# One block per quad of values in the first attention, two places for copied values, and key parts stored in three transfers

## What was changed

In the first attention the eight products of a quad with the values are issued in one block after one head of scores, not in two halves after two heads, and the projections, the transposed maxima and several steps of VectorE and ScalarE move by one to four places in the loop over k. The copied values have two places by the parity of the batch, in both attentions, and one semaphore for each place counts both transfers out of it. The parts of the keys are laid out in DRAM by term first, and are stored by three transfers, each of which reads one part several times, instead of six.

```diff
--- before.py
+++ after.py
@@ -41,7 +41,7 @@
 TOP = 1e30
 
 
-QK_OUT, MX_OUT, OS_FIRST, OS_LAST = 1, 5, 11, 3
+QK_OUT, MX_OUT, OS_FIRST, OS_LAST = 3, 6, 11, 4
 
 
 TERMS = ((0, 0), (1, 0), (2, 0), (0, 1), (1, 1), (0, 2))
@@ -91,10 +91,10 @@
         self.n0 = NB if before else 0
         if before:
             self.ldc, self.sp, self.mrow = before.ldc, before.sp, before.mrow
-            self.den, self.num, self.rT = before.den, before.num, before.rT
+            self.sent, self.rT = before.sent, before.rT
         else:
             self.ldc, self.sp, self.mrow = slots("ldc", U), slots("sp", 2), slots("mrow", 2)
-            self.den, self.num, self.rT = (one(w) for w in ("den", "num", "rT"))
+            self.sent, self.rT = slots("sent", 2), one("rT")
         if self.first:
             self.kp, self.yb = one("kp"), one("yb")
 
@@ -180,15 +180,16 @@
 def keys_stored(e, w, A, M, b):
 
     w.wait_ge(A.keys, 4 * (b + 1))
-    rows = M["keys_d"][b].rearrange("(i k) (g t) -> i g k t", k=8, g=8)
-    for k in range(6):
-        e.dma_start(rows[:, :, k, :], M["KW"][b % 2][:, TERMS[k][1], :]).then_inc(A.kept[b % 2], 16)
+    rows = M["keys_d"][b].rearrange("k i (g t) -> (i g) k t", g=8)
+    for j, lo, hi in ((0, 0, 3), (1, 3, 5), (2, 5, 6)):
+        part = M["KW"][b % 2][:, j, :].unsqueeze(1).to_broadcast([P, hi - lo, T // 2])
+        e.dma_start(rows[:, lo:hi, :], part).then_inc(A.kept[b % 2], 16)
 
 
 def keys_loaded(e, A, M, b):
 
     lo = 2048 * A.stack(b) + 1024
-    e.dma_start(M["QSall"][:, lo:lo + 1024], M["keys_d"][b]).then_inc(A.ldc[b % U], 16)
+    e.dma_start(M["QSall"][:, lo:lo + 1024], M["keys_d"][b].rearrange("k i x -> i k x")).then_inc(A.ldc[b % U], 16)
 
 
 def attention_sp(e, w, A, M, loads, behind_first=None):
@@ -240,10 +241,10 @@
         if within(b4):
             w.wait_ge(A.oe, (NQ // 2) * (b4 + 1))
             w.wait_ge(A.rr, b4)
-            e.dma_start(M["dn"][:, 0:2 * H], M["OS"][1:98:32, 0:NQ, :]).then_inc(A.den, 16)
+            e.dma_start(M["dn"][:, 0:2 * H], M["OS"][b4 % 2][1:98:32, 0:NQ, :]).then_inc(A.sent[b4 % 2], 16)
             on = M["on" + A.name]
             w.wait_ge(A.pm, b4 - len(on) + 1)
-            e.dma_start(on[b4 % len(on)][:, :], M["OS"][0:P:NQ, 0:NQ, :]).then_inc(A.num, 16)
+            e.dma_start(on[b4 % len(on)][:, :], M["OS"][b4 % 2][0:P:NQ, 0:NQ, :]).then_inc(A.sent[b4 % 2], 16)
         if within(b2):
             if A.first:
                 shift_rows()
@@ -267,7 +268,7 @@
         C, K, r = M["Cb"][b % U], M["KP"][b % 2], M["KR"]
         w.wait_ge(A.ldc[b % U], 16 * (b // U + 1))
 
-        w.wait_ge(A.kept[b % 2], 96 * (b // 2))
+        w.wait_ge(A.kept[b % 2], 48 * (b // 2))
         w.wait_ge(A.keys, 4 * b)
         e.tensor_copy(K[:, 0, :], C[:, :]).then_inc(A.keys, 1)
         w.wait_ge(A.keys, 4 * b + 1)
@@ -343,9 +344,8 @@
 
     def values_out(b, half):
         w.wait_ge(A.pv, NQ * b + 2 * half + 2)
-        w.wait_ge(A.den, 16 * (A.n0 + b))
-        w.wait_ge(A.num, 16 * (A.n0 + b))
-        e.activation(M["OS"][:, 2 * half:2 * half + 2, :], M["O"][:, :].rearrange("p (g t) -> p g t", g=2),
+        w.wait_ge(A.sent[b % 2], 32 * ((A.n0 + b) // 2))
+        e.activation(M["OS"][b % 2][:, 2 * half:2 * half + 2, :], M["O"][:, :].rearrange("p (g t) -> p g t", g=2),
                      ACT.Copy).then_inc(A.oe, 1)
 
     def exponentials(b, k):
@@ -539,14 +539,14 @@
             scores(t, k)
             if A.first:
 
-                if k == 1 and within(b0):
+                if k == 2 and within(b0):
                     projections(b0)
-                if k in (2, 3) and within(b4):
-                    values(b4, 3, k - 2)
-                if k == 5 and within(b2):
+                if k == 4 and within(b4):
+                    values(b4, 3, 0, 1)
+                if k == 6 and within(b2):
                     maxima(b2)
-                if k in (6, 7, 10, 11, 14, 15) and within(b3):
-                    values(b3, k // 4 - 1, k % 2)
+                if k in (7, 11, 14) and within(b3):
+                    values(b3, (7, 11, 14).index(k), 0, 1)
                 if k == 9 and within(b2):
                     context(b2)
                 if k == 12 and within(b5):
@@ -628,13 +628,13 @@
             e.tensor_tensor(part_of(S, 2), Q, part_of(S, 1), ALU.subtract).then_inc(A.res2, 1)
 
     def reciprocals(b):
-        w.wait_ge(A.den, 16 * (A.n0 + b + 1))
+        w.wait_ge(A.sent[b % 2], 32 * ((A.n0 + b) // 2 + 1))
         w.wait_ge(A.rT, 16 * (A.n0 + b))
         e.reciprocal(M["rdn"][:, 0:2 * H], M["dn"][:, 0:2 * H]).then_inc(A.rr, 1)
 
     def normalized(b):
         on = M["on" + A.name][b % len(M["on" + A.name])]
-        w.wait_ge(A.num, 16 * (A.n0 + b + 1))
+        w.wait_ge(A.sent[b % 2], 32 * ((A.n0 + b) // 2 + 1))
         w.wait_ge(A.rb, b + 1)
         e.tensor_tensor(on[:, :], M1[:, 256:512], on[:, :], ALU.mult).then_inc(A.on, 1)
 
@@ -658,13 +658,13 @@
             if A.first:
                 if b0 == 0 and k == 0:
                     first_normed()
-                if k == 0 and within(bn):
+                if k == (0 if t < 0 else 2) and within(bn):
                     statistics(bn)
                 if b0 == 0 and k in (2, 3):
                     parts(0, k - 2)
-                if k == 0 and within(b5):
+                if k == 4 and within(b5):
                     reciprocals(b5)
-                if k == 10 and within(b2):
+                if k == 9 and within(b2):
                     w.wait_ge(A.vt, b2 + 1)
                     w.wait_ge(A.pv, NQ * (b2 - 1))
                     w.wait_ge(M["w_w"], M["n_w"])
@@ -673,7 +673,7 @@
                         o = M["VA"][b2 % 2][:, a, 0:H, 0:32:NQ].rearrange("p (g c) r -> p c g r", c=4)
                         got = e.tensor_tensor(o, v(M1[:, 128 * a:128 * a + 128]), v(M["bv"][:, :]), ALU.add)
                     got.then_inc(A.va, 1)
-                if k == 13 and within(b5):
+                if k == 12 and within(b5):
                     normalized(b5)
             else:
 
@@ -735,7 +735,7 @@
         self.late = one("late")
 
         self.again = [one(f"again{u}") for u in range(E0 - PLACES)]
-        self.again0 = [96 * NB // 2, 96 * NB // 2, 32, 0, 0]
+        self.again0 = [48 * NB // 2, 48 * NB // 2, 32, 0, 0]
 
         self.at = {}
 
@@ -755,15 +755,15 @@
         e.dma_start(rows[:, GB * g:GB * g + GB, 0:T], M["XN"][:, GB * g:GB * g + GB, :]).then_inc(G.row, 16)
     for k in (6, 7):
 
-        e.dma_start(M["keys_d"].rearrange("b (i k) x -> k (b i) x", k=8)[k],
-                    d["hole"][:, 3072:4096].to_broadcast([NB * P // 8, 1024])).then_inc(B.kept[2], 16)
+        e.dma_start(M["keys_d"][:, k, :, :],
+                    d["hole"][:, 3072:4096].unsqueeze(1).to_broadcast([NB, P // 8, 1024])).then_inc(B.kept[2], 16)
     w.wait_ge(G.dve, G.at["wd"])
     e.dma_start(rows[:, :, T:ROW0], M["wd"]).then_inc(G.wrow, 16)
 
     def stack_ready(b):
 
         for k in range(2):
-            w.wait_ge(B.kept[k], 96 * NB // 2)
+            w.wait_ge(B.kept[k], 48 * NB // 2)
         w.wait_ge(B.kept[2], 32)
         keys_loaded(e, B, M, b)
         for got in holes(e, M, d, B.stack(b), second=True):
@@ -2094,7 +2094,7 @@
     Cbs = sb("Cb", [P, U, T])
     M["Cb"] = [Cbs[:, n, :] for n in range(U)]
     M["Xn"], OS, M["rd"] = sb("Xn", [P, T]), sb("OS", [P, 8, T]), sb("rd", [P, T])
-    M["OS"] = OS[:, 0:4, :]
+    M["OS"] = [OS[:, 4 * n:4 * n + 4, :] for n in range(2)]
     PXs = sb("PX", [P, 4, 1024])
     M["PX"] = [PXs[:, n, :] for n in range(4)]
     M["big0"], M["big1"] = (PXs[:, 2 * n:2 * n + 2, :].rearrange("p a c -> p (a c)") for n in range(2))
@@ -2174,7 +2174,7 @@
     M["yt_d"] = nc.dram_tensor("yt", [NB * C * K1, T], F32, kind="Internal").ap()
     M["xn_d"] = nc.dram_tensor("xn", [NB * C, ROW0], F32, kind="Internal").ap()
     M["ye_d"] = nc.dram_tensor("ye", [E0 * CAP + P, T], F32, kind="Internal").ap()
-    M["keys_d"] = nc.dram_tensor("keys", [NB, P, 4 * T], F32, kind="Internal").ap()
+    M["keys_d"] = nc.dram_tensor("keys", [NB, 8, P // 8, 4 * T], F32, kind="Internal").ap()
     M["ew_d"] = d["ew"]
     M["ctx_d"] = d["ctx"].rearrange("b c t -> c b t")
 
```

## The program it belongs to

```python
q = jnp.einsum('oc,bct->bot', Wq, x) + bq[None, :, None]
k = jnp.einsum('oc,bct->bot', Wk, c) + bk[None, :, None]
v = jnp.einsum('oc,bct->bot', Wv, c) + bv[None, :, None]
...
scores = jnp.einsum('bhkt,bhks->bhts', q, k) * SCALE
p = jax.nn.softmax(scores, axis=-1)
out = jnp.einsum('bhts,bhks->bhkt', p, v)
out = out.reshape(B, H * K, T)
return jnp.einsum('oc,bct->bot', Wo, out) + bo[None, :, None]
...
x = x + jnp.tanh(g_xattn[0]) * _L0_xattn_ref(_layernorm(x, axis=-1), ctx_2048, ...)
x = x + jnp.tanh(g_ffn[0]) * _L0_ffn_ref(_layernorm(x, axis=-1), ...)
x = x + jnp.tanh(g_xattn[1]) * _L1_xattn_ref(_layernorm(x, axis=-1), ctx_2048, ctx_2048, ...)
x = x + jnp.tanh(g_ffn[1]) * _L1_ffn_ref(_layernorm(x, axis=-1), ...)
```

## Where the time went without the edit

| what | before |
|---|---|
| time, median of 3 (lowest, highest) | 752.27 us (750.02, 753.14) |
| the profiled execution | 749.85 us, span 748.0 us |
| mean granted clock of TensorE | 0.961 |
| TensorE busy | 660.2 us (88%) |
| VectorE busy | 516.4 us (69%) |
| ScalarE busy | 384.4 us (51%) |
| GpSimd busy | 354.8 us (47%) |
| first attention, products with values | 43.8 to about 245.6 us |

### One profiled run, no edit

How to read it: one execution, slowest core, us unless ns; L and a number is a source line. 1 busy time by engine, 2 the same in 40 slices (tenths; PEclk the granted TensorE clock), 3 DMA queues, 4 the chain that set the end, 5 groups by cost and what they waited for, 6 DMA issues and landing times.

```text
span 748.0 us, 13953 instructions
## 1 busy us (share of the span) xinstructions
PE 660.2 (88%) x4737; PEld 353.2 (47%) x4738; DVE 516.4 (69%) x1238; ACT 384.4 (51%) x808; POOL 354.8 (47%) x409
## 2 busy tenths in 40 slices
PE   3898999999999999778854789999998999988997
PEld 2233334443334356667532344445443566665764
DVE  3888889998997599435366889998946833232326
ACT  2077888887888344224413556766722123333330
POOL 4755465664412100665258886731100057667435
PEclk9999999999999999979975989999999999998999
DMA  6945455665522660244654777755238022222128
GB/s 176 195 130 140 120 139 138 167 176 161 157 67 68 215 174 15 64 130 131 195 161 117 202 219 206 215 160 162 58 113 240 1 69 84 74 71 76 50 74 296
DMA packets 110153, 101.14 MB, mean 135 GB/s; under 512 B 26344, under 2 KB 95629, under 8 KB 109611
## 3 DMA queue, kind: packets, MB, share of 16 engines
q1 hardware_dynamic: 100259, 80.52, 38.2%
q0 software_dynamic: 8352, 18.74, 8.8%
q10 hardware_dynamic: 1472, 0.99, 0.5%
HBM read 58.49 MB, written 24.40 MB: 111 GB/s over the span
## 4 chain that ended last, share of the span: by engine, by line
PE 53%; DVE 18%; issue 9%; POOL 7%; DMA 5%; SPq 5%; ACT 1%; another core or an unknown queue 1%; POOLq 0%; DVEq 0%
PE O L483 9%; PE S L438 7%; PE ST L1574 6%; DVE mx L602 5%; PE ST L446 3%; POOL spare L308 3%; PE ST L1486 2%; PE M L1591 2%; PE S L1591 2%; SPq L185 2%; PE ST L972 2%; PE M L525 2%; PE M L532 2%; DMA Cb<-in_ctx 1%; DVE PX L1188 1%
## 5 line engine op out<-in xcount | busy, mean ns | idle before, releaser
L602 DVE TENSOR_REDUCE mx<-S 128x2 f32<-128x512 f32 x384 | 247.1, 681 | 32.8 <-PE S L438 31.4
L356 ACT ACTIVATE PX<-ST 128x512 f32<-128x512 f32 x384 | 213.2, 593 | 50.7 <-PE ST L446 42.0
L438 PE MATMUL S<-QS 62*128 62x256 bf16 (+1 forms) x768 | 147.4, 292 | 20.9 <-DVE mx L602 8.8
L446 PE MATMUL ST<-QS 64*128 64x256 bf16 (+1 forms) x768 | 138.1, 277 | 4.1 <-DMA QS<-mxT 2.7
L483 PE MATMUL O<-PX,VA 128*32 128x256 f32 x1536 | 123.2, 394 | 0.0
L438 PEld LDWEIGHTS S<-QS 62*128 62x128 bf16 (+1 forms) x768 | 52.6, 98 | 126.6 <-issue 65.8
L308 POOL DMA_INDIRECT spare<-ye,GI x64 | 67.9, 1060 | 27.2 <-issue 12.9
L1692 POOL DMA_INDIRECT PX<-xn,TI x39 | 39.8, 1021 | 61.2 <-DVE K1n L1886 37.5
L446 PEld LDWEIGHTS ST<-QS 64*128 64x128 bf16 (+1 forms) x768 | 57.2, 97 | 19.8 <-issue 7.9
L815 POOL DMA_INDIRECT PX<-xn,TI x32 | 33.7, 1053 | 61.5 <-DVE spare L1201 44.1
L1574 PE MATMUL ST<-EGU,Cb 128*128 x156 | 54.6, 473 | 4.5 <-issue 4.1
(11 more groups left out here) (296 smaller groups left out, 1134.0 us busy)
## 6 DMA issues: line engine op xcount, KB each, us to landing
QS<-QKs SPq DMA_DIRECT2D x93, 128.0 KB
QS<-keys SPq DMA_DIRECT2D x16, 512.0 KB
keys<-spare SPq DMA_DIRECT2D x96, 64.0 KB
QS<-QKs SPq DMA_DIRECT2D x93, 64.0 KB
EGU<-in_ew SPq DMA_DIRECT2D x16, 256.0 KB
xn<-spare SPq DMA_DIRECT2D x8, 512.0 KB, 10.4
ye<-QKc SPq DMA_DIRECT2D x32, 128.0 KB
VA<-in_val SPq DMA_DIRECT2D x16, 256.0 KB
```

The costliest lines, as they stand in the source:

```text
L356: e.activation(M["PX"][n // 2 % 4][:, 512 * (n % 2):512 * (n % 2) + 512], M["ST"][n % 3][:, :], ACT.Exp, scale=A.scale).then_inc(A.exp, 1)
L438: got = e.matmul(M["S"][n % 3][:, 256 * a:256 * a + 256], QS[:, 0, 128 * a:128 * a + 128], QS[:, 1, :], start=True, stop=True)
L446: got = e.matmul(M["ST"][(H * t + k) % 3][:, 256 * a:256 * a + 256], QS[:, 1, 128 * a:128 * a + 128], QS[:, 0, :], start=True, stop=True)
L602: e.tensor_reduce(M["mx"][b % 2][:, :, A.row_of_max(head)], M["S"][n % 3][:, :].rearrange("p (a s) -> p a s", a=2), AX.X, ALU.max, negate= ...
```

## Timing with the edit

Run time went up by 0.95%.

The changed kernel takes 761.0 us in the median against 753.18 us before: a ratio of 1.0095 with a 95% interval of 1.0069 to 1.0122. It is slower, where 743.5 us was forecast. The execution that was profiled after the change took 764.51 us with a span of 762.7 us, at the upper end of its runs, so the gap between the two traces (14.7 us) is larger than that between the medians (7.8 us).

What follows compares the result with a forecast made beforehand. The prediction took TensorE to set the pace in the first attention, with 15.4 us to save if it alone did; it kept 0.55 us a batch, 8.8 us over 16 batches, and forecast 743.5 us, range 737 to 751.5 us.

Steps and rivals of the forecast that it cites:

- the count of TensorE's work in a step: First attention: a quad with two heads of scores goes from 1.78 to 1.54 us, 0.96 us less a batch.
- The total of 15.4 us over 16 batches: First attention: the saving over 16 batches if TensorE alone set the pace, which the prediction said it won't.
- the discount: First attention: only 0.55 us a batch counted as kept of 0.96, so 8.8 us over 16 batches.
- ScalarE's eviction: First attention: ScalarE evicts quad 3 behind one more exponential, close ahead of quad 0; no separate size given.
- VectorE's load: First attention: VectorE busy 11.4 us a batch, left half a microsecond to wait in by a TensorE step of 11.9 us.
- what is saved ahead of 245 us: Whole kernel: time saved before 245 us should shift the rest of the kernel; no separate size given.
- the later places in the loop loosen waits: First attention: the second eviction place and the later steps of the projections loosen waits; no separate size given.
- SyncE's shorter queue: Three key stores in place of six relieve SyncE's queue; counted as nothing by itself.
- The strongest way to the other side: First attention: VectorE starves behind long blocks, TensorE waits; 9.6 us more, about 762 us; slower by over 0.5% given 0.09.

Runs made afterwards that it cites:

- the repaired kernel: The changed kernel, reciprocals left at k = 4, with the context loaded from ScalarE's queue at k = 11 of the step before: 744.08 us, ratio to before 0.9905.

## Review

### Why the prediction was wrong

**Main cause.** The forecast was 743.5 us, faster; measured were 761.0 us against 753.18 us. The cause is one line of the change, which moves VectorE's reciprocals in the first attention from k = 0 of a step, ahead of the wait for the projections, to k = 4 behind it. SyncE works its queue in order, and the transfer of the reciprocals stands in it ahead of half of the spreads, the copied values, the key stores and the load of the next context. Its wait for them rose from 9.4 to 47.3 us between 60 and 240 us. TensorE needs that context for its projections and waited 9.8 us for it where it had waited 4.1 us. With this line undone the kernel took 746.1 us (ratio to before 0.990); the same line alone, put into the kernel before, took 795.5 us (1.0543).

**The way it goes is shown too.** With the late reciprocals left in, but the context loaded from ScalarE's queue about 5 us ahead of the projections, the kernel took 744.1 us, though SyncE's queue still waited 49.0 us. With that load only 2.6 us ahead it took 756.4 us and TensorE still waited 7.5 us. A wait of the queue is no price in itself: with only the keys' part of the change it waited 27.4 us for reciprocals at k = 0, and the kernel took 751.4 us. So within the steps the missing context is what costs; neither the late spreads nor the late denominators cost anything there that shows.

**The late reciprocals cost once more, at the end.** Behind the last batch no context is loaded and TensorE has little else to do, so there it waits for the reciprocals' own transfer: 3.0 us in each of the five kernels that have the reciprocals at k = 4, while in the four that have them at k = 0 no matmul waits for it. From the last block of products with values to the first matmul with the shared expert's weights it is 18.0 us in the changed kernel, 18.1 with the context loaded in time, 13.9 with the reciprocals put back and 12.3 before. In the two profiled executions this end makes 5.7 of the 7.3 us by which the changed kernel reaches that matmul later; within the steps the harm and the gain of the blocks nearly cancel (1.65 us).

**It feeds on itself.** The reciprocals now stand behind the projections, and the projections behind the context, which stands in SyncE's queue behind the reciprocals. A context that is late makes the reciprocals of the same step late (in the longest step, of 17.36 us, VectorE took them 3.0 us after the delayed projection), and these the next context. This would explain steps of 15 to 17 us beside others of 11.9 us, and why the loss in the kernel before, where SyncE also had six key stores to issue in a step of 12.9 us, was largest; there, with one place for the copied values, ScalarE also waited 10.9 us for the transfer of values. How much each of these makes is argued and was not tried by itself.

**The clock doubles the price.** After the pauses the granted clock showed 1.2 GHz for 3 to 7 us: a block of sixteen products took 1.87 us behind a wait of 2.70 us, and 1.01 us elsewhere. From 60 to 240 us the mean granted clock was 0.95 against 1.00 before, about 18 us at the lower level, which by this estimate is up to 9 us lost, beside the 9.8 us of waiting. Together they give 19 us, near the 17.3 us by which the first attention reaches its last batch later (228.7 against 211.4 us) than with the context loaded in time. At the end of the first attention the clock showed 1.2 GHz again behind the wait of 3.0 us. Not every pause did this: the kernel before waited 2.84 us for a context once, at 64.2 us, and kept 2.4 GHz. The Trainium skill, "TensorE: Matmul & The Clock Gate", section "HAM oscillation — how this bites in real kernels", describes the same pattern: a wait for DMA within each turn of a loop lowers the clock, and the next turn starts cold. The trace agrees, in four of the steps between 60 and 180 us.

**What was right: the count of TensorE's work in a step.** The forecast said that a quad with two heads of scores goes from 1.78 to 1.54 us and a step from about 12.9 to 11.9 us. Without waits for the context the steps measured 12.86 us with half blocks (only the keys' part of the change made) and 11.92 us with whole ones (context loaded in time), 0.94 us less. The total of 15.4 us over 16 batches was too large: between these two kernels the last batch's values are projected 221.8 - 211.4 = 10.4 us earlier, as the first three and the last three steps gain at most 0.4 us each. Against the kernel before it is 226.6 - 211.4 = 15.2 us, but 4.8 us of that come with the shorter queue and the waits for the context that it removes; that this sum meets 15.4 us is chance.

**What was wrong beside the main cause: the discount.** The forecast kept only 0.55 of 0.96 us a batch, because VectorE, busy 11.4 us in a step, and ScalarE's eviction were thought to bind. VectorE's load was right: over eight steps of 11.92 us in the repaired kernel it was busy 11.5 us a step. But it did not bind, as TensorE was busy 95.28 of the same 95.36 us. Nor did the eviction: the weight loads of the products waited 4.2 us for it between 60 and 240 us, against 0.2 us before, inside steps that came to 11.92 us. That what is saved ahead of 245 us shifts the rest was wrong as well: of the 15.2 us in the repaired kernel's trace 9.9 us were left at the first matmul with the shared expert's weights, and 8.0 us at the end of the trace. So it is chance that the number 743.5 us lies next to the 744.1 us of the repaired kernel.

**The step that failed.** The forecast said that the later places in the loop loosen waits, and counted SyncE's shorter queue as nothing by itself. It had no term for the reciprocals' new place, which cost the changed kernel about 761.0 - 746.1 = 14.9 us. It looked at what each engine does in a step, and not at which step of VectorE the DMA queue waits for. The place of the reciprocals was in the diff, and the queue's order in the code; the trace before already had the waits of TensorE for the context and those of SyncE's queue for `rdn`, 11 of them with 9.4 us in all. SyncE's load wasn't nothing either. With the reciprocals at k = 0 the kernel took 746.1 us with three key stores and 753.0 us with six: without the shorter queue the blocks of sixteen bring nothing. The strongest way to the other side that was named, a VectorE starved behind each block, gave about 762 us, and that the changed kernel took 761.0 us is chance: with the blocks in place and only the reciprocals put back, VectorE's busy time between 60 and 240 us is higher than before (161.7 against 159.3 us).

**What stays open.** With the new order of the keys in DRAM the transfers of the second attention are slower: between 440 and 500 us packets of 4096 B took 267 ns in the median against 159 before. What this costs isn't settled. From the first to the last product with values the second attention took 134.3 us before, 138.8 after, 139.5 with the reciprocals put back, 134.0 with the keys put back, but only 135.4 with the keys part alone and 135.5 with the context loaded in time: 1 to 5 us by single traces. TensorE's wait there for the shift rows (2.7 us before, 8.8 after, 7.1 with the keys alone) does not settle it either: it was 7.5 us with the reciprocals moved alone, in the old order, and 3.8 us with the context loaded in time, in the new one. The context loaded in time together with the reciprocals at k = 0 was not run; by the traces it should also save the 3.0 us of waiting at the end of the first attention.

### What to carry to other kernels

When a step of a software pipeline is moved, look for the in-order DMA queue that waits for it, and list what stands behind it in that queue; the price is first that of the most urgent transfer there, and, where the pipeline drains and nothing covers it, also that of the one that waits. A load that gates TensorE should be issued with more lead than its slowest landing, from a queue that waits for nothing late: here some 5 us of lead from ScalarE's queue made the place of the reciprocals harmless within the steps, and 2.6 us did not. And a queue that issues for nearly the whole step, here about 12 of 12.9 us, can hide gains elsewhere until it is shortened.

### What the runs showed of the hardware

- The time from the issue of a 128 KB context to its first use wasn't a constant. In the kernel before, with six key stores ahead of it spread over 3.8 us, the projection that needs it started 2.2 to 2.3 us after the issue in batches 10 to 13. In the kernel after, with three stores issued in 1.5 to 1.8 us ahead of it, it was 2.4 to 4.3 us where TensorE waited for it. From ScalarE's queue it was 4.6 us for batch 13, with the DMA engines at nine tenths from 150.8 us on, and 5.4 us for batch 15. The Trainium skill, "DMA: Bandwidth & Descriptors", section "Issuing engines are not separate DMA queues", says that transfers started by different engines run on the same 16 DMA engines, and that another issuer saves only the issue time. With the load on ScalarE's queue 2.6 us ahead of the projections the first part fits: TensorE still waited 7.5 us for it. The second part falls short here: with some 5 us of lead the new queue took the kernel from 761.0 to 744.1 us, where the load's issue takes 0.3 to 1.3 us in SyncE's queue, because it no longer stood behind a wait.
- In the second attention, which reads 512 KB of keys a batch in rows of 4 KB, packets went more slowly with another order of these rows in DRAM: between 440 and 500 us a packet of 4096 B took 208 to 272 ns in the median of each of the five kernels with the new order (254 with the keys part alone, 267 after the change and with the reciprocals put back, 272 and 208 with the context on ScalarE's queue late and in time) and 159 ns in the four with the old one. Which of these packets are the reads of the keys isn't shown.
